# Output product of six head pairs: one f32 product in place of three half-precision passes

### What does this kernel compute?

```
h = layernorm(x) * (1 + ca) + sa
q, k, v = heads(h @ Wq), heads(h @ Wk), heads(h @ Wv)
weights = softmax(q @ k.T + bias[bucket(j - i)])
x = x + ga * ((weights @ v) @ Wo)          # Wo: 1024 x 128, f32
h = layernorm(x) * (1 + cb) + sb
x = x + gb * (expert(h) + shared(h))
```

### Which lines change?

The output product of pairs 0 to 5 takes `ctxT` and the raw f32 weights in one f32 matmul. `context_lo` and its tile and semaphore go, and the waits on it become waits on ScalarE's copy. The Wo columns of pairs 0 to 5 are no longer split, so ScalarE's cast and GpSimd's subtraction of a pair's weights cover 384 columns in place of 512 (pairs 6 and 7 did already).

```diff
         def split_cols(n):
-            return slice(n * PAIR_COLS, n * PAIR_COLS + (PAIR_COLS if n < LAST - 1 else WO))
+            return slice(n * PAIR_COLS, n * PAIR_COLS + WO)
...
-            def context_lo(n):
-                dve.wait_ge(ctx_out, n + 1)
-                dve.tensor_tensor(ctxT_lo[:, :], ctxT[:, :], ctxT[:, :].bitcast(BF16)[:, 1:2 * S:2],
-                                  ALU.subtract).then_inc(ctx_lo, 1)
...
                 reciprocals(it - 1, 0)
-                if it >= 2:
-                    context_lo(it - 2)
                 normalise(it - 1, 0)
...
             def turn_context(n):
...
                 if n > 0:
-                    pe.wait_ge(ctx_lo, n)
+                    pe.wait_ge(ctx_out, n)
...
             def out_product(n):
-                c = w_cols(n, WO)
-                c_hi = ctxT[:, :].bitcast(BF16)[:, 1:2 * S:2]
-                pe.wait_ge(ctx_lo, n + 1)
-                pe.matmul(WOUT[:, :], w_hi[:, c], c_hi, start=n == 0, stop=False)
-                pe.matmul(WOUT[:, :], w_lo[:, c], c_hi, start=False, stop=False)
-                pe.matmul(WOUT[:, :], w_hi[:, c], ctxT_lo[:, :], start=False, stop=n == LAST - 2).then_inc(wo_done, 1)
+                o = n * PAIR_COLS + WO
+                pe.wait_ge(ctx_out, n + 1)
+                pe.matmul(WOUT[:, :], w_raw[:, o:o + P], ctxT[:, :], start=n == 0, stop=n == LAST - 2).then_inc(wo_done, 1)
```

More of the change, by code:

```diff
@@ L171, in adaln_program @@
         ctxT = sb("ctxT", [P, S])
-        ctxT_lo = sb("ctxT_lo", [P, S], F16)
         attn_T = sb("attn_T", [P, S])
@@ L235, in adaln_program @@
         (proj_done, scores_done, tops_done, top_done, topT_done, mrow_done, qkv_hi, qkv_lo, exp_done, band_done,
-         lo_dve, lo_pool, pv_done, recip_done, norm_done, ctxT_done, ctx_out, ctx_lo, wo_done) = map(
+         lo_dve, lo_pool, pv_done, recip_done, norm_done, ctxT_done, ctx_out, wo_done) = map(
             sem, ("proj_done", "scores_done", "tops_done", "top_done", "topT_done", "mrow_done", "qkv_hi",
                   "qkv_lo", "exp_done", "band_done", "lo_dve", "lo_pool", "pv_done", "recip_done",
-                  "norm_done", "ctxT_done", "ctx_out", "ctx_lo", "wo_done"))
+                  "norm_done", "ctxT_done", "ctx_out", "wo_done"))
         diag_done, spread_gate, wo_ready = sem("diag_done"), sem("spread_gate"), sem("wo_ready")
```

### What did one profiled run look like?

How to read it: one execution, slowest core, us unless ns; L and a number is a source line. 1 busy time by engine, 2 the same in 40 slices (tenths; PEclk the granted TensorE clock), 3 DMA queues, 4 the chain that set the end, 5 groups by cost and what they waited for, 6 DMA issues and landing times.

```text
span 157.8 us, 3491 instructions; the slowest of 8 cores (152.8 to 157.8 us)
## 1 busy us (share of the span) xinstructions
PE 135.1 (86%) x1326; PEld 70.8 (45%) x1326; DVE 128.6 (81%) x212; ACT 88.5 (56%) x160; POOL 105.7 (67%) x127
## 2 busy tenths in 40 slices
PE   7446999599979999799899798897959979999982
PEld 2132125144634644626545365274636776334431
DVE  0098457479999999999999999999999987797532
ACT  3024638258877585677666657767643810276531
POOL 3067256649999999979989958887695999300000
PEclk9965569789999999999999999999999999999999
DMA  2799817982854584592363173066000000000002
GB/s 57 196 284 192 187 32 108 237 147 66 187 53 114 113 207 166 121 267 95 67 136 81 30 176 81 0 151 135 4 0 4 0 4 0 0 2 0 0 0 66
DMA packets 13472, 14.87 MB, mean 94 GB/s; under 512 B 3760, under 2 KB 9920, under 8 KB 13456
## 3 DMA queue, kind: packets, MB, share of 16 engines
q1 hardware_dynamic: 12992, 14.17, 37.8%
q0 software_dynamic: 176, 0.42, 1.8%
q10 hardware_dynamic: 288, 0.07, 0.2%
HBM read 8.05 MB, written 0.29 MB: 53 GB/s over the span
## 4 chain that ended last, share of the span: by engine, by line
DVE 54%; PE 24%; issue 8%; DMA 8%; ACT 2%; DVEq 1%; POOL 0%; POOLq 0%; ACTq 0%
DVE probs_lo L895 21%; DVE row_max L878 16%; DMA x<-in_x 4%; DMA op_b<-parts 3%; DVE v_lo L911 3%; DVE parts L905 2%; DVE ctxT_lo L900 2%; DVE ctx_n L940 2%; DVE xn L798 2%; PE twin L1436 2%; PE twin L1435 2%; PE twin L1438 2%; PE twin L1162 2%; PE twin L1422 2%; PE twin L1425 2%
## 5 line engine op out<-in xcount | busy, mean ns | idle before, releaser
L531 POOL TENSOR_TENSOR probs<-probs,exp_bias 128x218 f32<-128x218 f32 (+1 forms) x62 | 44.9, 743 | 14.0 <-ACT probs L631 13.3
L631 ACT ACTIVATE probs<-twin 128x512 f32<-128x512 f32 x64 | 36.4, 596 | 11.9 <-PE twin L1191 11.8
L895 DVE TENSOR_TENSOR probs_lo<-probs 128x512 f16<-128x512 f32 x39 | 40.0, 1056 | 0.1
L878 DVE TENSOR_REDUCE row_max<-twin 128x2 f32<-128x1024 f32 x28 | 33.9, 1214 | 3.7 <-PE twin L1162 3.7
L536 POOL TENSOR_TENSOR probs_lo<-probs 128x512 f16<-128x512 f32 x25 | 31.2, 1266 | 0.1
L1224 PE MATMUL twin<-v_hi,probs 128*128 128x65 f16 x240 | 23.3, 194 | 5.0 <-DVE ctx_n L940 3.0
L1179 PE MATMUL twin<-op_a 128*128 128x512 f16 x64 | 24.9, 389 | 1.6 <-DMA op_b<-parts 1.6
L1224 PEld LDWEIGHTS twin<-v_hi,probs 128*128 128x128 bf16 x240 | 21.8, 97 | 9.3 <-issue 5.9
L1191 PE MATMUL twin<-op_b 128*128 128x512 f16 x64 | 24.8, 387 | 0.0
L1225 PE MATMUL twin<-v_lo,probs 128*128 128x64 f16 x240 | 23.3, 193 | 0.0
L1226 PE MATMUL twin<-v_hi,probs_lo 128*128 128x65 f16 x240 | 23.3, 193 | 0.0
(11 more groups left out here) (168 smaller groups left out, 264.7 us busy)
## 6 DMA issues: line engine op xcount, KB each, us to landing
op_a<-parts SPq DMA_DIRECT2D x32, 128.0 KB, 2.7
exp_bias<-bias_scratch SPq DMA_DIRECT2D x7, 308.0 KB, 3.8
w_raw<-in_w SPq DMA_DIRECT2D x8, 256.0 KB, 10.3
op_b<-parts SPq DMA_DIRECT2D x16, 128.0 KB, 2.7
w_raw<-in_w SPq DMA_DIRECT2D x2, 768.0 KB, 5.4
op_b<-const_indicator SPq DMA_DIRECT2D x1, 1024.0 KB, 13.4
exp_bias<-bias_scratch POOLq DMA_DIRECT2D x1, 308.0 KB, 5.7
x<-in_x SPq DMA_DIRECT2D x1, 256.0 KB, 7.1
```

Of the source, the lines that this page charges most:

```text
L531: pool.tensor_tensor(probs[:, o + q0:o + q1], probs[:, o + q0:o + q1], exp_bias[:, g2 - c0:g2 - c0 - (q1 - q0):-1], ALU.mult).then_inc(ban ...
L631: act.activation(probs[:, o:o + S], st_bank(kt)[:, :], ACT.Exp).then_inc(exp_done, 1)
L878: dve.reduce_max(row_max[:, t:t + TPB + 1:TPB], s_twin(n, t)[:, :].rearrange("p (h c) -> p h c", c=S), AXX).then_inc(top_done, 2)
L895: dve.tensor_tensor(probs_lo[:, o:o + S], probs[:, o:o + S], probs[:, o:o + S].bitcast(BF16)[:, 1:2 * S:2], ALU.subtract).then_inc(lo_dve, 1)
```

### How fast was the old version?

| what | before |
|---|---|
| median time of 3 runs | 159.95 us |
| the profiled execution's own time | 159.62 us |
| span of its slowest core, shown here | 157.8 us |
| spans of the 8 cores | 152.8 to 157.8 us |
| TensorE matmul busy | 135.1 us (86%) x1326 |
| VectorE busy | 128.6 us (81%) x212 |
| ScalarE busy | 88.5 us (56%) x160 |
| GpSimd busy | 105.7 us (67%) x127 |
| chain that ended last, by engine | DVE 54%, PE 24%, issue 8%, DMA 8% |
| chain, line of `context_lo` (DVE ctxT_lo L900) | 2% |

### What did the forecast say?

The prediction took VectorE to set the pace in the loop over the pairs, with GpSimd close behind in one window. 4.5 us gained less 0.7 us gives 3.8 us off 159.95 us: 156.1 us, range 154.5 to 158.1 us.

### What happened to the run time?

Change in run time: -3.3%.

The changed kernel takes 154.27 us (median of 4 runs, 153.49 to 155.83); the kernel before, run beside it, 159.59 us (158.39 to 159.96). The ratio is 0.967, with a 95% interval of 0.958 to 0.977: faster by 5.3 us at the medians, and by 3.7 to 6.7 us by the interval.

The account below looks back on a forecast made before the run.

Parts of the forecast that it names:

- 0.75 us per turn, 4.5 us in all: Loop over the pairs, VectorE: one instruction fewer in each of six turns saves some 0.75 us per turn, 4.5 us.
- TensorE's price: Output product on TensorE: one f32 product, estimated 0.85 us against 0.67 us for three passes, 0.2 us per turn, 1.2 us.
- The toll of 0.7 us for GpSimd and TensorE together: Loop: 0.7 us taken off the 4.5 us for waits on GpSimd and the dearer product, mostly hidden in TensorE's gaps.
- the sum: Whole kernel: 4.5 - 0.7 = 3.8 us off 159.95 us, so 156.1 us.
- a gain of a few tenths at most: Weight splits of six pairs, mostly ahead of the loop: GpSimd and ScalarE lose a quarter, worth a few tenths at most.
- GpSimd's room of 0.5 us per turn in turns 2 and 3: Turns 2 and 3: GpSimd has only about 0.5 us of room, so part of the 0.75 us becomes waits for it.
- The rival, TensorE as the limit from the start: Loop: TensorE is itself the limit, each product's extra 0.2 us lands whole, 161.2 us; slower by over 0.5% given 0.04.

### Why was the prediction right in direction and short in size?

**The main cause.** The kernel became faster because one VectorE instruction per turn (the low part of the transposed context) left the line of the engine that set the pace. With that instruction put back alone into the changed kernel the time was 158.64 us, 1.0027 of the kernel before, and turns 2 to 7, from ScalarE's first copy of the transposed context to its seventh, took 72.3 us in place of the changed kernel's 68.0 us. With it taken out alone of the kernel before they took 66.8 us in place of 71.9 us on the three cores that kept full clock and an even turn 2 (67.8 to 68.4 us on the other five). Step by step, at full clock: the instruction out, 5.1 us less (66.8 us); the f32 product in, 0.5 us more (67.3 us); the narrower weight splits, 0.7 us more (68.0 us). That is 3.9 of the 5.3 us between the medians; the rest is below.

**0.75 us per turn, 4.5 us in all: right for the instruction, short for what it set off.** From reciprocal to normalisation the trace shows 0.20 in place of 0.94 us, so 0.74 us. But the instruction taken out alone gave 5.1 us, and in the changed kernel the turns gained 0.52, 0.90, 1.26, 0.86, 0.00 and 0.34 us. VectorE's making of the probabilities' low halves has no fixed length: 0.67 us at the shortest and 1.64 us at the longest in the same kernel, by when GpSimd reads its own operands. In turn 4 of the kernel before and of the changed one:

```profile
85.15 2.81 DVE L895 TENSOR_TENSOR probs_lo<-probs 128x512 f16<-128x512 f32 x2
```

```profile
80.97 1.98 DVE L894 TENSOR_TENSOR probs_lo<-probs 128x512 f16<-128x512 f32 x2
```

Two instructions took 0.83 us less, now that they fell differently against GpSimd's, and that turn gained more than was removed. In turn 6 it went the other way, before and changed:

```profile
110.12 2.48 DVE L895 TENSOR_TENSOR probs_lo<-probs 128x512 f16<-128x512 f32 x4
```

```profile
104.15 3.27 DVE L894 TENSOR_TENSOR probs_lo<-probs 128x512 f16<-128x512 f32 x4
```

Four took 0.79 us more, and the turn gained nothing. The Trainium skill, SBUF — State Buffer, section "Who interferes with whom", says that a VectorE instruction with two inputs in SBUF contends with a GpSimd instruction that reads SBUF. By the same section the port pair they share is locked to one of them at a time, and the order of issue decides which one is blocked. The trace agrees: the low part of v, one of whose inputs lies in PSUM, takes 0.67 to 0.69 us in all eight of its records, and the removed split, with two inputs in SBUF, took 0.81 to 1.16 us. At the end of turn 1 the same low half took 1.56 us where GpSimd's began 0.03 us ahead of it, and 0.81 us where VectorE began first.

**TensorE's price: the product mis-sized, the effect small.** I estimated 0.85 us for the f32 product from one of 256 columns; it takes 0.96 us in turns 2 to 5 and 0.86 us in turns 6 and 7, which is 0.28 and 0.19 us over the three passes, 1.5 us in all and not 1.2 us. The Trainium skill, FP8 and Floating Point Precision, section "TensorE Precision Notes", counts four passes for a true FP32 product. The trace lies on either side of that, 0.96 and 0.86 us beside four times 0.22 us for a half-precision pass. Put alone into the kernel before, the f32 product left turns 2 to 7 at 72.0 us, so it was free while VectorE set the pace. With VectorE's split taken out it costs 0.5 us (67.3 against 66.8 us).

**The toll of 0.7 us for GpSimd and TensorE together: the sum met the loop by luck.** 4.5 us less the toll is 3.8 us, and the loop gave 3.9 us, but as 5.1 us less a toll of 1.2 us. TensorE took 0.5 us of the toll. The other 0.7 us was the narrower weight splits, which the prediction had as a gain of a few tenths at most: with them back at 512 columns turns 2 to 7 took 67.3 us. The narrower splits made it 68.0 us, since one more of VectorE's low halves, at the end of turn 1, came second to GpSimd's (1.56 in place of 0.81 us). That step failed in sign. GpSimd's room of 0.5 us per turn in turns 2 and 3 was misread too: it was read from 73 to 86 us, which is the second half of turn 3 and the first of turn 4. By turns GpSimd was busy 12.80 of 12.80 us in turn 2 and 11.25 of 12.60 us in turn 3.

**The step that failed: nothing was allowed for what lies ahead of the loop.** The sum, 156.1 us, took the loop for nearly all that could move, and the low end of its range, 154.5 us, left 1.6 us for everything else. Between the medians there are 5.3 us, 1.4 us more than the loop gave, and the sum started from 159.95 us, while the kernel before took 159.59 us beside the changed one. That 0.36 us is a part of the miss, and more than the 0.23 us by which 154.27 us lies under the range. The interval of the gain, 3.7 to 6.7 us, already holds the loop's 3.9 us without any rest. In the profiled pair the rest lies ahead of the loop. In the first pair of profiles the slowest core reached its first context copy at 54.6 us before and 52.5 us after the change; in a second pair, of the same two kernels, at 53.4 and 53.3 us. So that stretch moves by about 1 us between two profiles of one program, while the loop of the slowest core repeated to 0.1 us. Of the 2.1 us in the first pair, 1.1 us lies between the first exponentials and the first context copy: 24.2 us at a granted clock of 0.95 against 23.1 us at 1.00, so a spell of lower clock on the slowest core of the kernel before. The other 1.0 us lies ahead of the first exponentials. The weight splits, which the change shortens there, show no such gain: with them wide the time was 0.972 of before (0.956 to 0.987), and the first exponentials came no later on the mean of the cores (18.9 us after the first normalised row, changed kernel 18.6 and 19.1 us in its two profiles). What the runs don't settle is whether a part of the rest belongs to the change: the long stretch before the first copy was on four and one of eight cores in the two profiles of the kernel before and on none of sixteen in those of the changed one, and nothing tells chance from cause there.

**The rival, TensorE as the limit from the start, fell.** It wanted 161.2 us and the f32 product's price whole on the chain. After the change TensorE is indeed 44% of the chain, which passes through the f32 product in turns 2 to 5, and VectorE waits for TensorE's rough scores in four turns (0.45 us in turn 4, 0.25 us before). But this came with VectorE's relief, and it costs 0.5 us in the loop and not 1.5 us: with the f32 product alone in the kernel before, the loop kept its 72.0 us.

### What carries over to other kernels?

An instruction taken from the line of the engine that sets the pace is worth its distance between starts, here 0.74 us per turn, if the others have that much room; check them afterwards, since in turns 3 to 5 three engines are now busy for over 95% of the turn, and it can be more: here 5.1 us for six times 0.74 us. A dearer instruction on an engine that waits is free until then: 0.19 to 0.28 us more per f32 product cost nothing before and about 0.1 us per turn after. Work on engines that share a port is priced by the pairing and not by the instruction: taking 0.24 us off GpSimd cost the loop 0.7 us. Before a longer turn is put down to such a pairing, read its granted clock: turn 7 took 10.9 us at 1.00 and 12.5 us at 0.86 on two cores of the changed kernel.

### What did the hardware show that was not expected?

- The same 128x512 subtraction on VectorE takes 0.67 to 1.64 us by what GpSimd is doing, and in the rows at the end of turn 1 the one that starts first is the one that keeps its time (VectorE 0.81 us first, 1.56 us second).
- A change of 0.24 us in one GpSimd instruction moves the whole pattern of a turn by 0.7 us, and then the pattern locks again: the three turns behind it take 11.70, 11.68 and 11.69 us with the narrow splits and 11.69 us each with the wide ones.
- Cores that run the same program differ by a step and not by a little, and the step is mostly one of the clock. With VectorE's split taken out alone, turns 2 to 7 took 66.8 us on three cores and 68.3 to 68.4 us on four; those four had a granted clock of 0.86 in turn 7 (12.28 to 12.29 us) and the others 1.00 (10.74 to 10.76 us). One core took 67.8 us at full clock, with 12.48 us in turn 2 where the others took 11.48 us.
- An f32 matmul of 512 columns is recorded as two instructions and takes 0.96 us by starts, or 0.86 us in turns 6 and 7, where its first weight load began 0.21 us ahead of it; its weight loads take 0.19 us each, those of the half-precision passes 0.10 us. The Trainium skill, TensorE: Matmul & The Clock Gate, section "Weight-path perf modes — Fast Weight Load (FWL) and DoubleRow", has the fast weight load on for 128 weights of any type but FP32, and the trace agrees.
